# One layer of a Trainium2 decoder kernel: scores in two column groups, value products in two row groups

## Chip, cores and metric

One Trainium2 chip, one core. The metric is device time in microseconds for one execution of the whole program. Inputs stay in HBM until the program loads them.

## What is computed

The reference is a stack of four blocks over `x` of 16 batches, 64 positions and 512 features. Each block adds an attention and a feed-forward part to `x`, each after a layer norm. Counted from one, the third block's attention is the one that the change touches:

```python
x = x + _L0_xattn_ref(_layernorm(x), ctx, ...);  x = x + _L0_ffn_ref(_layernorm(x), ...)
x = x + _L1_xattn_ref(...);                      x = x + _L1_ffn_ref(...)
x = x + _L2_xattn_ref(_layernorm(x), ctx, mask, q_proj_w, k_proj_w, v_proj_w, o_proj_w, q_norm_w, k_norm_w)
x = x + _L2_ffn_ref(...)
x = x + _L3_xattn_ref(...);                      x = x + _L3_ffn_ref(...)

def _L2_xattn_ref(...):                  # 32 heads, 8 key/value heads, head size 128
    q = rmsnorm(x @ q_proj_w.T by head)  # 64 queries of each batch
    k = rmsnorm(ctx @ k_proj_w.T by kv head);  v = ctx @ v_proj_w.T by kv head   # 64 keys of each batch
    scores = q @ k.T / sqrt(128) + mask
    out = softmax(scores) @ v
    return out @ o_proj_w.T
```

## The kernel before

One program with one instruction stream per engine, ordered by hand; semaphores tie them together. `attention(l, ...)` is written once and used for three layers, `L1`, `L2` and `L3`. A step `n` of a layer handles one tile `t` of 128 tokens (`NB = 2` batches of 64 positions) for one key/value head with its `HG = 4` query heads. `L2` has 8 such heads and 8 tiles, so 64 steps, and it alone has `tiles = 1`: its keys are 64 per batch (`l.keys = 64`), both batches in one 128-row tile. `L1` and `L3` have 128 keys per batch (`tiles = 2`).

Within a full step TensorE does, in this order: `project(n + 2)` (first the kv products into `ps["kv"]`, then q into `ps["q"]`), `transpose_qk(n + 1)`, `transpose_p(n)`, `project_out(n - 1)` into `ps["y"]`, `scores(n + 1)`, `values(n)`.

- `scores` (line 643): four fp32 products, one for each pair of heads and batch. Stationary are 128 columns of `qT` (two heads of 64 queries), moving are the 64 keys of that batch. The fp32 product is issued as two instructions. Result: 128 rows by 256 columns in `ps["s"]`.
- VectorE applies mask, maximum and subtraction (`score_rest`, lines 1588 and 1594), ScalarE the exponential, VectorE the normalisation (`probs`).
- `transpose_p` (line 658): two transposes put the probabilities into `ps["pT"][:, 0:256]`, keys of batch 0 on rows 0 to 63 and of batch 1 on rows 64 to 127.
- ScalarE copies that into `pTh` (fp32r, the high part) and VectorE subtracts it into `pTl` (the low part). For `L2` both lie block-diagonally in 128x512: the batch-0 block in columns 0 to 255, the batch-1 block in 256 to 511, zeros elsewhere. The zeros are written once by four memsets at the layer's start (line 1644).
- `values` (lines 370 to 372, `passes`): three products, high by high, low by high and high by low parts, with 128 stationary columns of `v` and 512 moving columns of `pTh` or `pTl`, into `ps["oT"]`.
- `oT_out` (ScalarE, line 774) and `oT_rest` (VectorE, line 1267) split `ps["oT"]` into `oTh` and `oTl`, reordered by head; `project_out` multiplies them with the output weights, and VectorE adds `ps["y"]` to `X` (`x_update`).

On VectorE the order of a full step is: `score_rest(n)`, `oT_rest(n - 1)`, `probs(n)`, `v_rest(n + 2)`, `sum_squares(n + 2)`, `kT_out(n + 1)`, `pT_rest(n)`, `hats(n + 2)`, `x_update(n - 1)`. On ScalarE: `oT_out(n - 1)`, `exps(n)`, `v_and_squares(n + 2)`, `qT_out(n + 1)`, `pT_out(n)`, then a piece of weight preparation. GpSimd computes `rnorm` between `sum_squares` and `hats`.

`windowed_attention`, the attention of the first layer, contains `head_sum` (line 427): fp32 products with 32 stationary columns whose results go to rows 0, 32, 64 or 96 of one bank. Line 531 (`gates_T`) transposes 64 columns in one feed-forward part.

Of the kernel before, what the change touches and what calls it, by code (L numbers as in the profile page):

```python
# [20 lines left out]
F32 = mybir.dt.float32  # L21
# [3 lines left out]
P = 128  # L25
D = 512
KD = D // P
B, S = 16, 64
T = B * S // P
HG = 4  # L30
NB = 2
# [39 lines left out]
def build(nc, a):  # L71
# [16 lines left out]
    with ExitStack() as ctx:  # L88
        used = nc.sbuf_usable_end - nc.sbuf_bytes_remaining

        def at(name, shape, dt, offset):

            n = int(np.prod(shape[1:])) * 4
            return nc.alloc_sbuf_tensor_at(name, shape, dt, offset=offset), offset + (n + 31) // 32 * 32
# [54 lines left out]
        qT, o = at("qT", [P, HG * P], F32, o)  # L149
        kT, o = at("kT", [P, 2 * P], F32, o)  # L150
# [7 lines left out]
        pTh, o = at("pT_hi", [P, 4 * P], F32R, o)  # L158
        pTl, o = at("pT_lo", [P, 4 * P], F32R, o)
        oTh, o = at("oT_hi", [P, 4 * P], F32R, o)  # L160
        oTl, o = at("oT_lo", [P, 4 * P], F32R, o)
# [64 lines left out]
        ps = {}  # L226
# [5 lines left out]
        def sem(name):  # L232
            if name not in sems:
                sems[name] = ctx.enter_context(nc.semaphore(name))
            return sems[name]
# [26 lines left out]

        e_bank = lambda j: ps[("s", "pT", "oT")[j % 3]]
        out_bank = lambda t: ps[("s", "pT", "oT", "y")[t % 4]]

        def lr_bank(t, cols):

            return ps["kT"][:, 256 * t:256 * t + cols] if t < 2 else ps[("s", "pT")[t % 2]][:, 0:cols]
# [93 lines left out]
        def _(pe):  # L362
# [3 lines left out]
            def passes(out, groups):  # L366

                n = len(groups)
                for k, (sh, sl, mh, ml) in enumerate(groups):
                    pe.matmul(out, sh, mh, start=(k == 0), stop=False)  # L370
                    pe.matmul(out, sh, ml, start=False, stop=False)  # L371
                    last = pe.matmul(out, sl, mh, start=False, stop=(k == n - 1))  # L372
                return last
# [222 lines left out]
            def attention(l, phase, fill):  # L596

                d, cols = l.d, l.cols
# [35 lines left out]
                def scores(n):  # L634

                    pe.wait_ge(sem("qT_ev"), n + 1)
                    pe.wait_ge(sem("kT_ev"), n + 1)
                    pe.wait_ge(sem("ssub"), n)
                    
                    for hp in range(2):  # L640
                        for b in range(NB):
                            c = (hp * NB + b) * l.keys
                            last = pe.matmul(ps["s"][:, c:c + l.keys], qT[0:d, (b * 2 + hp) * P:(b * 2 + hp + 1) * P],  # L643
                                             kT[0:d, b * l.keys:(b + 1) * l.keys], start=True, stop=True)
                    last.then_inc(sem("s_mm"), 1)

                def transpose_p(n):
                    pe.wait_ge(sem("prob"), n + 1)
                    pe.wait_ge(sem("pT_lo"), n)
                    if l.tiles == 2:  # L650
                        for b in range(NB):
                            for hp in range(2):
                                c = (hp * NB + b) * P
                                last = pe.transpose(ps["pT"][:, (b * 2 + hp) * P:(b * 2 + hp + 1) * P],
                                                    sc[:, c:c + P], ident[:, :])
                    else:
                        for hp in range(2):
                            last = pe.transpose(ps["pT"][:, hp * P:(hp + 1) * P], sc[:, hp * P:(hp + 1) * P],
                                                ident[:, :])
                    last.then_inc(sem("pT_mm"), 1)  # L660

                def values(n, v):
                    pe.wait_ge(sem("pT_lo"), n + 1)
                    pe.wait_ge(sem("v_lo"), n + 1)
                    pe.wait_ge(sem("oT_lo"), n)
                    if l.tiles == 2:
                        for b in range(NB):
                            c = slice(b * 2 * P, (b + 1) * 2 * P)
                            last = passes(ps["oT"][0:d, c], [(vh[v][:, b * d:(b + 1) * d], vl[v][:, b * d:(b + 1) * d],
                                                              pTh[:, c], pTl[:, c])])  # L670
                    else:
                        last = passes(ps["oT"][0:d, :], [(vh[v][:, 0:d], vl[v][:, 0:d], pTh[:, :], pTl[:, :])])
                    last.then_inc(sem("av_mm"), 1)

                def project_out(n, t, slot, g, spare=0):
# [28 lines left out]
                for i in range(0, l.groups // 2):  # L704
                    for s in range(2 * T):
                        n = i * (2 * T) + (n0 + s)
# [62 lines left out]
        def _(act):  # L769
# [3 lines left out]
            def copy(out, in_):  # L773
                return act.activation(out, in_, ACT.Copy)  # L774
# [149 lines left out]
            def attention(l, f, phase):  # L924
                d = l.d
# [27 lines left out]
                def pT_out(n):  # L953
                    act.wait_ge(sem("pT_mm"), n + 1)
                    act.wait_ge(sem("av_mm"), n)
                    if l.tiles == 2:
                        copy(pTh[:, :], ps["pT"][:, :]).then_inc(sem("pT_hi"), 1)
                    else:
                        for b in range(NB):
                            last = copy(pTh[b * S:(b + 1) * S, b * 2 * P:(b + 1) * 2 * P],  # L960
                                        block_of(b))
                        last.then_inc(sem("pT_hi"), 1)

                def block_of(b):

                    return ps["pT"][b * S:(b + 1) * S, 0:2 * P]

                by_head = lambda v: v[0:d, :].rearrange("p (h b q) -> p b h q", h=HG, b=NB)
                from_batch = lambda v: v[0:d, :].rearrange("p (b h q) -> p b h q", b=NB, h=HG)

                def oT_out(n):
                    act.wait_ge(sem("av_mm"), n + 1)
                    act.wait_ge(sem("y_mm"), n)
                    if not l.packed:
                        copy(by_head(oTh), from_batch(ps["oT"])).then_inc(sem("oT_hi"), 1)
                        return
                    copy(by_head(oTh)[:, :, 0:3], from_batch(ps["oT"])[:, :, 0:3])
                    for c in range(3):
                        last = copy(oTh[d:P, c * P:(c + 1) * P].rearrange("p (b q) -> p b q", b=NB), tail_of(c))
                    last.then_inc(sem("oT_hi"), 1)  # L980
# [17 lines left out]
                for i in range(0, l.groups // 2):  # L998
                    for s in range(2 * T):
                        n = i * (2 * T) + (n0 + s)  # L1000
# [18 lines left out]
                        else:  # L1019
                            qT_out(n + 1)  # L1020
                        pT_out(n)

                        c = s % T - 1
# [232 lines left out]
        def _(dve):  # L1256
# [9 lines left out]
            def sub(out, in0, in1):  # L1266
                return dve.tensor_tensor(out, in0, in1, ALU.subtract)  # L1267
# [260 lines left out]
            def attention(l, norm_w, phase, dequantise=None):  # L1528
                d, keys = l.d, l.keys
# [75 lines left out]

                def pT_rest(n):
                    dve.wait_ge(sem("pT_hi"), n + 1)
                    if l.tiles == 2:
                        sub(pTl[:, :], ps["pT"][:, :], pTh[:, :].bitcast(F32)).then_inc(sem("pT_lo"), 1)
                    else:  # L1610
                        for b in range(NB):
                            c = slice(b * 2 * P, (b + 1) * 2 * P)
                            r = slice(b * S, (b + 1) * S)
                            last = sub(pTl[r, c], ps["pT"][r, 0:2 * P], pTh[r, c].bitcast(F32))
                        last.then_inc(sem("pT_lo"), 1)

                by_head = lambda v: v[0:d, :].rearrange("p (h b q) -> p b h q", h=HG, b=NB)
                from_batch = lambda v: v[0:d, :].rearrange("p (b h q) -> p b h q", b=NB, h=HG)

                def oT_rest(n):  # L1620
                    dve.wait_ge(sem("oT_hi"), n + 1)
                    if not l.packed:
                        sub(by_head(oTl), from_batch(ps["oT"]), by_head(oTh).bitcast(F32)).then_inc(sem("oT_lo"), 1)
                        return
                    sub(by_head(oTl)[:, :, 0:3], from_batch(ps["oT"])[:, :, 0:3], by_head(oTh)[:, :, 0:3].bitcast(F32))
                    for c in range(3):
                        out, hi = [v[d:P, c * P:(c + 1) * P].rearrange("p (b q) -> p b q", b=NB) for v in (oTl, oTh)]
                        last = sub(out, tail_of(c), hi.bitcast(F32))
                    last.then_inc(sem("oT_lo"), 1)
# [7 lines left out]
                    dve.tensor_tensor(X[:, t, :], X[:, t, :], ps["y"][:, :], ALU.add).then_inc(sem("x_add"), 1)  # L1637

                n0 = l.n0
                if l.tiles == 1:  # L1640

                    for v in (pTh, pTl):
                        for b in range(NB):
                            dve.memset(v[b * S:(b + 1) * S, (1 - b) * 2 * P:(2 - b) * 2 * P].bitcast(F32), 0.0)
                for k in range(2):
                    v_rest(n0 + k, k)
                    sum_squares(n0 + k)
# [9 lines left out]
                for i in range(0, l.groups // 2):  # L1657
                    for s in range(2 * T):
                        n = i * (2 * T) + (n0 + s)
# [192 lines left out]
```

## Time and profile before

| | |
|---|---|
| median of 3 runs | 2029.01 us (2028.16 to 2031.01) |
| the profiled execution's own time | 2028.04 us |
| span in that profile | 2026.2 us |
| TensorE matmuls busy | 1961.4 us (97%) |
| TensorE weight loads busy | 1654.8 us (82%) |
| VectorE busy | 1440.7 us (71%) |
| ScalarE busy | 780.2 us (39%) |
| GpSimd busy | 591.9 us (29%) |

The profile is of one execution. PE is TensorE's matmuls, PEld its weight loads, which run beside them. Records of matmuls overlap, since one is still passing through the array when the next begins; the distance of two starts is the cost of the first, not the length of its record. A form such as `128*64` means 128 active rows by 64 active columns.

### The profile page before, as it was taken

Reading aid. Unit: us, or ns where it says so; the run is one execution under the profiler, and the core shown is the slowest. Engines: PE = TensorE matmul, PEld = TensorE weight load, DVE = VectorE, ACT = ScalarE, POOL = GpSimd, SP = SyncE. Lnnn points to the kernel's source line nnn. Section 1 sums busy time; section 2 is a strip of 40 time slices with the busy share of each in tenths; the row PEclk is TensorE's granted clock in tenths of the full one; section 3 lists DMA queues with packets and bytes.
Section 4 is the critical chain, followed back from the end, with each engine's and each line's share of the span. In section 5 each row is a group of like instructions: output and inputs, shape, how many; then the busy total and the mean of one; then the engine's idle time right before and its main releaser. Section 6 shows DMA issues by size and latency. Waiting matters only on the chain.

```text
span 2026.2 us, 31371 instructions
## 1 busy us (share of the span) xinstructions
PE 1961.4 (97%) x11702; PEld 1654.8 (82%) x11702; DVE 1440.7 (71%) x2824; ACT 780.2 (39%) x1583; POOL 591.9 (29%) x389
## 2 busy tenths in 40 slices
PE   8797899999989999999999998999999999999999
PEld 2133799999868888888888886899999999998987
DVE  7998577777866676776666767566666767676785
ACT  2241533433453444444344333333333333333333
POOL 5895411110032232222222214222221313122212
PEclk9999999999999999999999999999999999999999
DMA  5102100100021011011011001010100101010001
GB/s 145 42 0 47 52 28 19 34 28 3 2 73 38 24 45 38 24 45 37 25 45 37 27 5 62 16 45 16 37 27 27 38 24 42 20 37 27 27 1 42
DMA packets 29765, 68.50 MB, mean 34 GB/s; under 512 B 6192, under 2 KB 7344, under 8 KB 29616
## 3 DMA queue, kind: packets, MB, share of 16 engines
q1 hardware_dynamic: 29232, 65.97, 10.6%
q8 instruction: 95, 1.56, 0.3%
q10 hardware_dynamic: 384, 0.52, 0.1%
q14 instruction: 54, 0.44, 0.1%
HBM read 60.13 MB, written 2.10 MB: 31 GB/s over the span
## 4 chain that ended last, share of the span: by engine, by line
PE 84%; DVE 6%; POOL 4%; issue 3%; ACT 1%; DMA 0%; DVEq 0%; POOLq 0%; ACTq 0%
PE ps_y L370 7%; PE ps_y L372 7%; PE ps_y L371 7%; PE ps_q L370 7%; PE ps_q L372 7%; PE ps_q L371 7%; PE ps_s L643 6%; PE ps_kv L372 6%; PE ps_kv L371 6%; PE ps_kv L370 6%; PE ps_qT L628 3%; POOL pv_prod L1199 3%; PE ps_oT L370 2%; PE ps_oT L372 2%; PE ps_oT L371 2%
## 5 line engine op out<-in xcount | busy, mean ns | idle before, releaser
L1141 POOL TENSOR_TENSOR rnorm<-meansq,mhalf 128x5 f32<-128x5 f32 (+1 forms) x128 | 159.2, 1244 | 959.1 <-DVE meansq L1548 959.1
L1544 DVE TENSOR_REDUCE sumsq<-squares 128x5 f32<-128x640 f32 (+1 forms) x128 | 113.5, 887 | 286.7 <-ACT squares L940 286.7
L370 PE MATMUL ps_kv<-wqkv_hi,hT_hi 128*128 128x256 f32 (+1 forms) x1024 | 287.1, 280 | 1.5 <-DVE qk_hat L1563 1.5
L774 ACT ACTIVATE oT_hi<-ps_oT 128x512 fp32r<-128x512 f32 (+2 forms) x256 | 117.9, 461 | 442.5 <-PE ps_oT L372 441.3
L372 PE MATMUL ps_kv<-wqkv_hi,hT_lo 128*128 128x256 f32 (+1 forms) x1024 | 287.3, 281 | 0.0
L371 PE MATMUL ps_kv<-wqkv_lo,hT_hi 128*128 128x256 f32 (+1 forms) x1024 | 286.9, 280 | 0.0
L370 PE MATMUL ps_y<-wo_hi,oT_hi 128*128 128x512 f32 x608 | 253.4, 417 | 3.3 <-DVE oT_lo L1267 3.2
L370 PE MATMUL ps_q<-wqkv_hi,hT_hi 128*128 128x512 f32 (+1 forms) x640 | 246.9, 386 | 0.0
L372 PE MATMUL ps_q<-wqkv_hi,hT_lo 128*128 128x512 f32 (+1 forms) x640 | 245.7, 384 | 0.0
L371 PE MATMUL ps_q<-wqkv_lo,hT_hi 128*128 128x512 f32 (+1 forms) x640 | 245.5, 384 | 0.0
L372 PE MATMUL ps_y<-wo_hi,oT_lo 128*128 128x512 f32 x608 | 240.6, 396 | 0.0
L371 PE MATMUL ps_y<-wo_lo,oT_hi 128*128 128x512 f32 x608 | 240.1, 395 | 0.0
L1097 POOL TENSOR_TENSOR wqkv_lo<-stage,wqkv_hi 128x768 fp32r<-128x768 f32 (+3 forms) x88 | 147.2, 1676 | 237.7 <-ACT wqkv_hi L774 237.7
L370 PEld LDWEIGHTS ps_kv<-wqkv_hi,hT_hi 128*128 128x128 f32 x1024 | 196.7, 192 | 5.2 <-issue 2.3
L371 PEld LDWEIGHTS ps_kv<-wqkv_lo,hT_hi 128*128 128x128 f32 x1024 | 197.1, 192 | 2.5
L372 PEld LDWEIGHTS ps_kv<-wqkv_hi,hT_lo 128*128 128x128 f32 x1024 | 197.0, 192 | 0.0
L940 ACT ACTIVATE squares<-ps_q 128x512 f32<-128x512 f32 x128 | 76.6, 598 | 282.5 <-PE ps_q L372 282.5
L643 PEld LDWEIGHTS ps_s<-kT,qT 128*128 128x128 f32 (+1 forms) x1280 | 167.2, 191 | 17.4 <-ACT qT L774 3.4
L643 PE MATMUL ps_s<-kT,qT 128*128 128x64 f32 (+2 forms) x1280 | 165.5, 272 | 2.8 <-ACT qT L774 1.5
L1267 DVE TENSOR_TENSOR oT_lo<-ps_oT,oT_hi 128x512 fp32r<-128x512 f32 (+2 forms) x256 | 132.9, 519 | 23.1 <-ACT oT_hi L774 20.5
L372 PEld LDWEIGHTS ps_q<-wqkv_hi,hT_lo 128*128 128x128 f32 x640 | 124.6, 195 | 20.4
L370 PEld LDWEIGHTS ps_q<-wqkv_hi,hT_hi 128*128 128x128 f32 x640 | 125.2, 196 | 14.6
(317 smaller groups left out, 4147.3 us busy)
## 6 DMA issues: line engine op xcount, KB each, us to landing
stage<-in_l_qkv SPq DMA_DIRECT2D x64, 384.0 KB, 3.0
stage<-in_l_o SPq DMA_DIRECT2D x36, 512.0 KB, 3.7
stage<-in_l_qkv SPq DMA_DIRECT2D x16, 288.0 KB, 2.8
v_by_head<-v_padded SPq DMA_DIRECT2D x32, 66.0 KB, 2.3
ctxn<-in_ctx SPq DMA_DIRECT2D x8, 256.0 KB, 5.2
x<-in_x SPq DMA_DIRECT2D x4, 512.0 KB, 7.4
ctxT<-in_ctxT SPq DMA_DIRECT2D x1, 2048.0 KB, 7.9
out_x<-x SPq DMA_DIRECT2D x8, 256.0 KB, 2.0
```

Source lines behind the costliest of these rows:

```text
L370: pe.matmul(out, sh, mh, start=(k == 0), stop=False)
L371: pe.matmul(out, sh, ml, start=False, stop=False)
L372: last = pe.matmul(out, sl, mh, start=False, stop=(k == n - 1))
L628: pe.transpose(ps["qT"][0:d, h * P:(h + 1) * P], hat[:, h * d:(h + 1) * d], ident[:, :])
L643: last = pe.matmul(ps["s"][:, c:c + l.keys], qT[0:d, (b * 2 + hp) * P:(b * 2 + hp + 1) * P], kT[0:d, b * l.keys:(b + 1) * l.keys], start=T ...
L774: return act.activation(out, in_, ACT.Copy)
L940: act.activation(sq[:, 0:HG * d], ps["q"][:, 0:HG * d], ACT.Square).then_inc(sem("squared"), 1)
L1097: return pool.tensor_tensor(out, in0, in1, ALU.subtract)
L1141: pool.tensor_tensor(rs[:, 0:k], ms[:, 0:k], mhalf[:, 0:k], ALU.pow).then_inc(sem("rnorm"), 1)
L1199: pool.tensor_tensor(even[:, :, :], even[:, :, :], odd[:, :, :], ALU.add).then_inc(sem("pair"), 1)
L1267: return dve.tensor_tensor(out, in0, in1, ALU.subtract)
L1544: dve.tensor_reduce(ss[:, 0:nq], sq[:, 0:nq * d].rearrange("p (h c) -> p h c", h=nq), AX.X, ALU.add)\
```

## The change

Only the layer with `tiles = 1` (`L2`) changes its work.

- Each of the four score products is cut into two with 64 stationary columns (one head each). They write rows 0 to 63 and rows 64 to 127 of `ps["s"]`, and so use two different column groups of the array.
- The block-diagonal layout goes. `pTh` and `pTl` hold 128x256; each value product becomes two, one on rows 0 to 63 (batch 0) into `ps["oT"][:, 0:256]`, one on rows 64 to 127 (batch 1) into `ps["pT"][:, 256:512]`, another bank.
- ScalarE and VectorE handle pT in one instruction instead of two, and oT in two instead of one.
- The four memsets go.
- `transpose_p` waits also for `oT_lo` of the step before, because its bank now holds a part of that step's result.

```diff
+        def batch_oT(b):
+            return ps["oT"][:, 0:2 * P] if b == 0 else ps["pT"][:, 2 * P:4 * P]
...
-                            last = pe.matmul(ps["s"][:, c:c + l.keys], qT[0:d, (b * 2 + hp) * P:(b * 2 + hp + 1) * P],
-                                             kT[0:d, b * l.keys:(b + 1) * l.keys], start=True, stop=True)
+                            heads = 2 if l.tiles == 1 else 1
+                            m = P // heads
+                            for r in range(0, P, m):
+                                q = (b * 2 + hp) * P + r
+                                last = pe.matmul(ps["s"][r:r + m, c:c + l.keys], qT[0:d, q:q + m],
+                                                 kT[0:d, b * l.keys:(b + 1) * l.keys], start=True, stop=True)
...
                     pe.wait_ge(sem("pT_lo"), n)
+                    if l.tiles == 1:
+                        pe.wait_ge(sem("oT_lo"), n)
...
-                        last = passes(ps["oT"][0:d, :], [(vh[v][:, 0:d], vl[v][:, 0:d], pTh[:, :], pTl[:, :])])
+                        for st_, mv_, first, end in ((vh, pTh, True, False), (vh, pTl, False, False),
+                                                     (vl, pTh, False, True)):
+                            for b in range(NB):
+                                r = slice(b * S, (b + 1) * S)
+                                last = pe.matmul(batch_oT(b), st_[v][r, 0:d], mv_[r, 0:2 * P], start=first, stop=end)
...
-                        for b in range(NB):
-                            last = copy(pTh[b * S:(b + 1) * S, b * 2 * P:(b + 1) * 2 * P],
-                                        block_of(b))
-                        last.then_inc(sem("pT_hi"), 1)
+                    n_p = l.tiles * 2 * P
+                    copy(pTh[:, 0:n_p], ps["pT"][:, 0:n_p]).then_inc(sem("pT_hi"), 1)
...
+                    if l.tiles == 1:
+                        for b in range(NB):
+                            last = copy(by_head(oTh)[:, b], batch_oT(b).rearrange("p (h q) -> p h q", h=HG))
+                        last.then_inc(sem("oT_hi"), 1)
+                        return
...
-                            last = sub(pTl[r, c], ps["pT"][r, 0:2 * P], pTh[r, c].bitcast(F32))
-                        last.then_inc(sem("pT_lo"), 1)
+                    n_p = l.tiles * 2 * P
+                    sub(pTl[:, 0:n_p], ps["pT"][:, 0:n_p], pTh[:, 0:n_p].bitcast(F32)).then_inc(sem("pT_lo"), 1)
...
+                    if l.tiles == 1:
+                        for b in range(NB):
+                            last = sub(by_head(oTl)[:, b], batch_oT(b).rearrange("p (h q) -> p h q", h=HG),
+                                       by_head(oTh)[:, b].bitcast(F32))
+                        last.then_inc(sem("oT_lo"), 1)
+                        return
...
-                if l.tiles == 1:
-                    for v in (pTh, pTl):
-                        for b in range(NB):
-                            dve.memset(v[b * S:(b + 1) * S, (1 - b) * 2 * P:(2 - b) * 2 * P].bitcast(F32), 0.0)
```

## Rows read from the trace of the kernel before

**Rows 1.** The page: busy time by engine, the chain that ended last.
```profile
PE 1961.4 (97%) x11702; PEld 1654.8 (82%) x11702; DVE 1440.7 (71%) x2824; ACT 780.2 (39%) x1583; POOL 591.9 (29%) x389
...
PE 84%; DVE 6%; POOL 4%; issue 3%; ACT 1%; DMA 0%; DVEq 0%; POOLq 0%; ACTq 0%
```

**Rows 2.** Sums by stage: the third layer's stretch, busy us (and instructions) by engine.
```profile
core 0: us, PE busy (x) PEld busy (x) DVE busy (x) ACT busy (x) POOL busy (x), PEclk, DMA share, GB/s
...
605.00:1196.00 591.00, 588.55 (x3379) 513.11 (x3378) 409.07 (x1011) 246.28 (x549) 165.01 (x113) 1.00 0.11 33
```

**Rows 3.** Timeline of PE, one step: start us, us from first start to last end.
```profile
803.24 0.40 PE L372 MATMUL ps_y<-wo_hi,oT_lo 128*128 128x512 f32 x1
803.48 1.00 PE L643 MATMUL ps_s<-kT,qT 128*128 128x64 f32 x8
804.29 0.48 PE L370 MATMUL ps_oT<-pT_hi,v_hi 128*128 128x512 f32 x1
804.61 0.40 PE L371 MATMUL ps_oT<-pT_lo,v_hi 128*128 128x512 f32 x1
...
805.08 0.28 PE L370 MATMUL ps_kv<-wqkv_hi,hT_hi 128*128 128x256 f32 x1
...
809.88 0.38 PE L658 MATMUL ps_pT<-ident,scores 128*128 128x128 f32 x2
...
812.89 1.00 PE L643 MATMUL ps_s<-kT,qT 128*128 128x64 f32 x8
```

**Rows 4.** The same, narrowed to the scores' first 0.1 us.
```profile
803.48 0.33 PE L643 MATMUL ps_s<-kT,qT 128*128 128x64 f32 x2
```

**Rows 5.** Timeline of PEld (weight loads) in that step.
```profile
803.25 1.09 PEld L643 LDWEIGHTS ps_s<-kT,qT 128*128 128x128 f32 x8
804.26 0.19 PEld L370 LDWEIGHTS ps_oT<-pT_hi,v_hi 128*128 128x128 f32 x1
804.37 0.19 PEld L371 LDWEIGHTS ps_oT<-pT_lo,v_hi 128*128 128x128 f32 x1
```

**Rows 6.** The score matmuls of the third layer: duration ns min/median/max, first and last start.
```profile
L643 PE MATMUL ps_s<-kT,qT x512: 218/275/294, 604.9 to 1197.1; 128*128 128x64 f32 x171
```

**Rows 7.** Timeline of PE: products of 136 columns in a feed-forward part.
```profile
206.53 0.28 PE L370 MATMUL ps_s<-f_hi,hT_hi 128*128 128x136 f32 x1
206.65 0.28 PE L371 MATMUL ps_s<-f_lo,hT_hi 128*128 128x136 f32 x1
```

**Rows 8.** Timeline of PE: 32-column products of the first layer, four column groups.
```profile
60.05 0.63 PE L427 MATMUL ps_y<-prods,head_sum 128*32 128x512 f32 x3 [0.68 <-DVE prods L1339]
60.07 0.62 PE L427 MATMUL ps_y<-prods_of_first,head_sum 128*32 128x512 f32 x1
...
60.51 0.60 PE L427 MATMUL ps_y<-prods,head_sum 128*32 128x512 f32 x3
```

**Rows 9.** Timeline of PEld: the weight loads of those products' first pass.
```profile
60.05 0.12 PEld L427 LDWEIGHTS ps_y<-prods,head_sum 128*32 128x32 f32 x3 [1.59 <-DVE prods L1339]
60.07 0.11 PEld L427 LDWEIGHTS ps_y<-prods_of_first,head_sum 128*32 128x32 f32 x1
```

**Rows 10.** Timeline of PE: transposes of 64 columns after full-width ones.
```profile
570.69 0.66 PE L389 MATMUL ps_kv<-ident,xn 128*128 128x128 f32 x4
571.18 0.60 PE L531 MATMUL ps_qT<-ident,gated 128*64 128x128 f32 x4
```

**Rows 11.** Timeline of DVE (VectorE) in the same step as rows 3.
```profile
801.96 0.85 DVE L1267 TENSOR_TENSOR pT_lo<-ps_pT,pT_hi 64x256 fp32r<-64x256 f32 x2
803.16 0.29 DVE L1563 TENSOR_TENSOR qk_hat<-ps_kv,rnorm 128x128 f32<-128x128 f32 x1 [0.35 <-POOL rnorm L1141]
805.91 0.69 DVE L1267 TENSOR_TENSOR oT_lo<-ps_oT,oT_hi 128x512 fp32r<-128x512 f32 x1
```

**Rows 12.** Timeline of DVE at the start of the third layer.
```profile
595.84 0.29 DVE L1267 TENSOR_TENSOR v_lo<-ps_kv,v_hi 128x128 fp32r<-128x128 f32 x1
596.67 0.82 DVE L1544 TENSOR_REDUCE sumsq<-squares 128x5 f32<-128x640 f32 x1 [0.53 <-ACT squares L940]
```

More of the change, by code:

```diff
@@ L955, in pT_out @@
                     act.wait_ge(sem("av_mm"), n)
-                    if l.tiles == 2:
-                        copy(pTh[:, :], ps["pT"][:, :]).then_inc(sem("pT_hi"), 1)
-                    else:
-                        for b in range(NB):
-                            last = copy(pTh[b * S:(b + 1) * S, b * 2 * P:(b + 1) * 2 * P],
-                                        block_of(b))
-                        last.then_inc(sem("pT_hi"), 1)
-                def block_of(b):
-                    return ps["pT"][b * S:(b + 1) * S, 0:2 * P]
+                    n_p = l.tiles * 2 * P
+                    copy(pTh[:, 0:n_p], ps["pT"][:, 0:n_p]).then_inc(sem("pT_hi"), 1)
                 by_head = lambda v: v[0:d, :].rearrange("p (h b q) -> p b h q", h=HG, b=NB)
@@ L1607, in pT_rest @@
                     dve.wait_ge(sem("pT_hi"), n + 1)
-                    if l.tiles == 2:
-                        sub(pTl[:, :], ps["pT"][:, :], pTh[:, :].bitcast(F32)).then_inc(sem("pT_lo"), 1)
-                    else:
-                        for b in range(NB):
-                            c = slice(b * 2 * P, (b + 1) * 2 * P)
-                            r = slice(b * S, (b + 1) * S)
-                            last = sub(pTl[r, c], ps["pT"][r, 0:2 * P], pTh[r, c].bitcast(F32))
-                        last.then_inc(sem("pT_lo"), 1)
+                    n_p = l.tiles * 2 * P
+                    sub(pTl[:, 0:n_p], ps["pT"][:, 0:n_p], pTh[:, 0:n_p].bitcast(F32)).then_inc(sem("pT_lo"), 1)
                 by_head = lambda v: v[0:d, :].rearrange("p (h b q) -> p b h q", h=HG, b=NB)
@@ L1639, in attention @@
                 n0 = l.n0
-                if l.tiles == 1:
-                    for v in (pTh, pTl):
-                        for b in range(NB):
-                            dve.memset(v[b * S:(b + 1) * S, (1 - b) * 2 * P:(2 - b) * 2 * P].bitcast(F32), 0.0)
                 for k in range(2):
```

## Prediction

> **What bounds the kernel now.** I read the page first, then the sums by stage, then one step of the third layer on each engine. On the page, matmuls take 97% of the span and 84% of the chain that ended last [rows 1]. In the third layer alone, 605 to 1196 us, PE is busy 588.55 of 591.00 us at a granted clock of 1.00 (the 2.4 GHz level), VectorE 409.07 and ScalarE 246.28 [rows 2]. Busy matmuls overlap, so the cost of a piece is read from starts: the time from its first matmul's start to the next piece's. In the step shown, scores start at 803.48 and those of the next step at 812.89, 9.41 us later [rows 3]. The layer's 512 score instructions (eight a step, so 64 steps) start from 604.9 to 1197.1 us [rows 6]; by 63 steps that is 9.40 on average, so every step runs at that pace and TensorE sets it.
>
> Inside the step I read what each piece waits for.
>
> Scores: eight instructions of 64 columns, two for each of four products (fp32 goes in two passes). The first two are recorded from 803.48 over 0.33 us [rows 4]; with a record of about 0.275 the second starts 0.053 after the first. All eight span 1.00 us [rows 3], so the last starts 0.725 after the first: the other six starts are (0.725 - 0.053)/6 = 0.112 apart. Eight loads of 128 columns span 1.09 with records of about 0.19, hence one every 0.9/7 = 0.13 with the first one early, and the two value loads that follow are 0.11 apart [rows 5]. So the stream of 64 columns needs 0.053 and the load of 128 columns 0.111: scores are bound by their loads, twice over.
>
> Values: three products of 512 columns. The first is recorded at 804.29 but the next starts 0.32 later, and from there the next two take 0.47, 0.235 each [rows 3]: the first stood some 0.08 for its load, which was issued only at 804.26 [rows 5]. So I count scores as 803.48 to 804.37 = 0.89 (eight loads at 0.111) and values as 804.37 to 805.08 = 0.71. Together 1.60 us of 9.41.
>
> **The change part by part.**
>
> Scores: each product becomes two of 64 stationary columns, one per half of the array's columns. A load is now 64 columns, 0.111/2 = 0.056 by the proportion, and the stream stays 0.053, so each half has eight instructions 0.056 apart. What decides is whether the halves run side by side. The first layer shows it for four column groups: three 32-column products, each recorded at about 0.62, lie within 0.63 us, and one of a fourth group starts at 60.07 [rows 8]; the loads of all four start within 0.02 us [rows 9], though each holds 32 columns, by the proportion 0.028. The next pass starts at 60.51, again three of the four within 0.02 [rows 8]. A pass of 512 columns streams for 8 x 0.053 = 0.43, so the first pass ran from about 60.08: all four loads were done then, 0.03 after they began. So neither streams nor loads of different column groups queue behind each other, and issue costs about 0.007 per pair. Sixteen pairs need 0.11 us of issue, less than they take. Scores: seven pitches of 0.056, then the values' first load of 0.119 (below) instead of 0.111: 0.39 + 0.12 = 0.51. Saved: 0.38 a step. Were the halves to run one behind the other, 16 x 0.056 = 0.89, nothing saved.
>
> Values: three products of 128 rows and 512 columns, half of whose rows are zeros, become six of 64 rows and 256 columns, in the two halves of the array's rows and two PSUM banks. A product of 256 columns with a 128-column load takes 0.1185: products of only 136 columns start 0.12 apart [rows 7], so that is the load's pace, and 256 columns stream in 0.11, half of the 512 that take at most 0.235 with their load hidden. Side by side: 3 x 0.1185 = 0.36, saved 0.35. One behind the other: 6 x 0.1185 = 0.71, nothing saved. No row here has two row groups; the nearest are the column groups of [rows 8, 9], so I take side by side and keep the other end as a rival. Sum of both: 0.73 a step.
>
> Switches: after the change PE goes per step from full array to column halves, to row halves, to full array. The nearest row is a run of four 64-column transposes after four full-width ones. Four span 0.60 and two of the full-width kind 0.38 [rows 10, 3], so one costs 0.11 and four 0.44; the run begins 0.49 after the start of the four before it. That is a switch at 0.05 at most, but these sit at column 0 and may not count as another layout, so it is the lower end. The upper end: the array runs empty and the next load is not hidden. A 512-column record is 0.40 against a pitch of 0.235 [rows 3], a tail of 0.165; a load record is 0.19 [rows 5]. With 64-column loads at 0.19 - 0.056 = 0.13, three switches cost 3 x 0.165 + 0.13 + 0.19 + 0.19 = 1.00, less the 0.12 already counted as exposed: 0.88. I take a value near the lower end: no tail, but the scores' first load (0.056) and that of kv (0.119) no longer under the product before them, 0.17. The Trainium skill has a rule against the change here (TensorEngine Tiling (Array Packing), Key Properties): changing the tiling mode drains the engine. By that rule the upper end is the likelier, by the row the lower; no run yet shows a true switch.
>
> Evictions: ScalarE and VectorE each do one pT operation over 128x256 instead of two over 64x256, and two oT operations instead of one; at 246 and 409 of 591 us busy [rows 2] neither is the bound. On the path to values the pT part only gets earlier: pT_lo now ends at 802.81 (801.96 + 0.85), 1.5 us before values [rows 11, 3]. oT_lo ends at 806.60 and its first reader on PE starts at 809.88 [rows 11, 3].
>
> The new wait, transpose_p for oT_lo: behind it in PE's queue stand project_out, scores and values. It costs nothing: VectorE computes oT_rest(n-1) ahead of probs(n), and transpose_p already waits for the latter.
>
> The four memsets stand ahead of v_lo at the layer's start; the sum of squares behind it stands 0.53 us for ScalarE anyway [rows 12], so removing them gives 0.
>
> Next late: hat_k for the next projection ends 803.45, kv starts at 805.08 [rows 11, 3]; 0.73 off the time between still leaves 0.9. So PE stays the bound at 8.7 to 8.9 us a step.
>
> Sum: the first step's scores are followed by a standing wait for the hats, and the last steps hang on latencies; I count 62 of 64 steps. 62 x (0.73 - 0.17) = 62 x 0.56 = 34.7 us off the profiled run's 2028.04 (0.97 below the median of the runs): 1993.3.
>
> **The rivals.**
>
> A, row halves do not overlap, scores do: saved 0.38 - 0.17 to 0.38, that is 13 to 24 us: 2004 to 2015. For it: no row shows row groups, and loads set the pace. Against: column groups load side by side.
>
> B, switches cost half of their upper end (0.3 to 0.65): 62 x 0.08 to 62 x 0.43 saved, 2001 to 2023.
>
> C, full drains: 0.88 a step against 0.73, 62 x 0.15 = 9 us lost: 2037, slower than before. It decides from 0.73 a step, about 0.24 a switch. If in addition one part does not overlap, 62 x 0.5 = 31 us lost, 2059. For it: a change of layout three times in each of 64 steps. Against: the pitch in [rows 10].
>
> D, nothing overlaps and switches are free: the groups queue one behind the other at the same total of load columns: 2026 to 2030. Against it stands [rows 8].
>
> **How the numbers follow.** Forecast (both parts overlap, switches 0 to 0.3): 1983 to 2002, chance 0.52. A 0.14, B 0.11, D 0.08, C 0.15. Within 0.2% (4 us, about what a measurement of this kernel can tell from no change) lies D alone. Faster 0.52 + 0.14 + 0.11 = 0.77, same 0.08, slower 0.15. The range leaves out C and some of D: from 1980 (64 steps at 0.73 give 1981) to 2028.
>
> **What the profile would show.** Scores: 16 instructions of 128*64, in two interleaved sequences each about 0.056 apart; values: six of 64*128, starting in pairs. From the first score to the first kv product about 1.05 us instead of 1.60, and a step of 8.85. A gap before the first score, the first value or the first kv product is the price of a switch. If values start one every 0.12, A holds; if the scores' sixteen starts take 0.9, D. The forecast fails if the switches together cost over 0.3 a step, or if PE begins to stand for hats or pT_lo.

## The result and the profile after

The changed kernel takes 2016.11 us (median of five, 2015.91 to 2017.54). Four runs of the kernel before, made beside it, took 2028.16 to 2031.68 us with a median of 2030.01; a fifth took 6271.24 us, which nothing on record explains, and is left out. The ratio is 0.9934 with a 95% interval of 0.9923 to 0.9944, so 0.66% of the time went, some 13 us: faster, as forecast, but less than half of the 35 us forecast. The time lies within the stated range, 1980 to 2028, but that range was wide enough to hold rivals A and B as well.

The gain lies in the third layer and nowhere else. From its first to its last score instruction it took 592.2 us [rows 6]; now:

```profile
L651 PE MATMUL ps_s<-kT,qT x1024: 222/222/271, 605.2 to 1184.2; 128*64 128x64 f32 x171
```

that is 579.0 us, 13.2 less. TensorE is still the bound. Sums by stage, columns as in [rows 2]:

```profile
605.00:1184.00 579.00, 575.91 (x4080) 478.64 (x4080) 382.50 (x1012) 222.17 (x550) 164.80 (x113) 1.00 0.11 34
```

The clock is granted in full (1.00) as before. A step on PE, to be laid beside [rows 3]:

```profile
808.48 0.40 PE L376 MATMUL ps_y<-wo_hi,oT_lo 128*128 128x512 f32 x1
808.80 0.69 PE L651 MATMUL ps_s<-kT,qT 128*64 128x64 f32 x16
809.42 0.38 PE L686 MATMUL ps_oT<-pT_hi,v_hi 64*128 64x256 f32 x1
809.42 0.38 PE L686 MATMUL ps_pT<-pT_hi,v_hi 64*128 64x256 f32 x1
809.64 0.27 PE L686 MATMUL ps_oT<-pT_lo,v_hi 64*128 64x256 f32 x1
809.64 0.27 PE L686 MATMUL ps_pT<-pT_lo,v_hi 64*128 64x256 f32 x1
809.76 0.28 PE L686 MATMUL ps_oT<-pT_hi,v_lo 64*128 64x256 f32 x1
809.76 0.28 PE L686 MATMUL ps_pT<-pT_hi,v_lo 64*128 64x256 f32 x1
809.97 0.39 PE L374 MATMUL ps_kv<-wqkv_hi,hT_hi 128*128 128x256 f32 x1
810.20 0.28 PE L375 MATMUL ps_kv<-wqkv_lo,hT_hi 128*128 128x256 f32 x1
...
818.00 0.69 PE L651 MATMUL ps_s<-kT,qT 128*64 128x64 f32 x16
```

and its weight loads, beside [rows 5]:

```profile
808.25 0.19 PEld L376 LDWEIGHTS ps_y<-wo_hi,oT_lo 128*128 128x128 f32 x1
808.80 0.55 PEld L651 LDWEIGHTS ps_s<-kT,qT 128*64 128x64 f32 x16 [0.37 <-issue]
809.42 0.18 PEld L686 LDWEIGHTS ps_oT<-pT_hi,v_hi 64*128 64x128 f32 x1
809.42 0.18 PEld L686 LDWEIGHTS ps_pT<-pT_hi,v_hi 64*128 64x128 f32 x1
809.53 0.19 PEld L686 LDWEIGHTS ps_oT<-pT_lo,v_hi 64*128 64x128 f32 x1
...
809.97 0.19 PEld L374 LDWEIGHTS ps_kv<-wqkv_hi,hT_hi 128*128 128x128 f32 x1
```

What to see there:

- The step is 818.00 - 808.80 = 9.20 us, 0.21 less than 9.41. About 62 such steps make 13 us, the whole result.
- Both halves run side by side, in both parts. Sixteen score instructions take 0.69 from first start to last end where eight took 1.00; the value products start in pairs, and so do their loads.
- Between the pieces the array is empty. The last product of `project_out` (y) starts at 808.48; before, the scores followed 0.24 behind [rows 3], and their first load had gone ahead under it, at 803.25 for a product at 803.48 [rows 5]. Now the first score load starts only at 808.80, 0.32 behind. The last value pair starts at 809.76 and streams for about 0.11; the kv load starts at 809.97, 0.10 after that. Before, the first loads of the scores and of kv ran under the product ahead of them ([rows 5] and the line below); now each piece begins with a load in the open: the second value pair starts 0.22 behind the first, the third only 0.12 behind the second, and the second kv product starts 0.23 behind the first instead of 0.12.

The kv load of the kernel before, 0.23 ahead of its product at 805.08 [rows 3]:

```profile
804.85 0.20 PEld L370 LDWEIGHTS ps_kv<-wqkv_hi,hT_hi 128*128 128x128 f32 x1
```

### The profile page after: what moved, and what is told of

The parts are those of the page before. It is cut to its first block, busy times and chain, and to the rows that moved or that the text cites. A ratio compares the mean times of both kernels' runs of the same rounds, so it can differ in the third digit from the quotient of the medians.

```text
span 2014.3 us, 32776 instructions
## 1 busy us (share of the span) xinstructions
PE 1948.0 (97%) x12406; PEld 1619.2 (80%) x12406; DVE 1412.1 (70%) x2820; ACT 755.4 (38%) x1583; POOL 592.3 (29%) x389
## 4 chain that ended last, share of the span: by engine, by line
PE 83%; DVE 7%; POOL 5%; issue 3%; ACT 1%; DMA 0%; DVEq 0%; POOLq 0%; ACTq 0%
PE ps_y L374 7%; PE ps_y L376 7%; PE ps_y L375 7%; PE ps_q L374 7%; PE ps_q L376 7%; PE ps_q L375 7%; PE ps_kv L374 6%; PE ps_kv L376 6%; PE ps_kv L375 6%; PE ps_s L651 6%; PE ps_qT L632 3%; POOL pv_prod L1209 3%; PE ps_pT L664 2%; PE ps_oT L686 2%; PE ps_kT L634 1%
## 5 line engine op out<-in xcount | busy, mean ns | idle before, releaser
L374 PE MATMUL ps_kv<-wqkv_hi,hT_hi 128*128 128x256 f32 (+1 forms) x1024 | 294.4, 287 | 1.8 <-DVE qk_hat L1573 1.8
L788 ACT ACTIVATE oT_hi<-ps_oT 32x128 fp32r<-32x128 f32 (+3 forms) x256 | 104.2, 407 | 445.7 <-PE ps_oT L376 276.8
L651 PEld LDWEIGHTS ps_s<-kT,qT 128*64 128x64 f32 (+2 forms) x1792 | 135.3, 160 | 34.8 <-issue 23.0
L651 PE MATMUL ps_s<-kT,qT 128*64 128x64 f32 (+2 forms) x1792 | 145.2, 248 | 2.8 <-ACT qT L788 1.5
L375 PEld LDWEIGHTS ps_q<-wqkv_lo,hT_hi 128*128 128x128 f32 x640 | 124.9, 195 | 14.5
```

What stands on the lines that cost most here:

```text
L651: last = pe.matmul(ps["s"][r:r + m, c:c + l.keys], qT[0:d, q:q + m], kT[0:d, b * l.keys:(b + 1) * l.keys], start=True, stop=True)
```

## The experiments

**Theory.** A change of layout (full array, column halves, row halves) costs the time in which the array runs empty, about 0.10 us from the end of the last stream to the next load, and the load behind it in the open. Three such changes a step eat most of what the halves give. **Rival.** There is no price of changes; each part simply gains less than was worked out, and the parts add up.

**Each part alone.** The score part alone:

```diff
-                            last = pe.matmul(ps["s"][:, c:c + l.keys], qT[0:d, (b * 2 + hp) * P:(b * 2 + hp + 1) * P],
-                                             kT[0:d, b * l.keys:(b + 1) * l.keys], start=True, stop=True)
+                            for r in range(0, P, m):          # m = 64 in the third layer
+                                q = (b * 2 + hp) * P + r
+                                last = pe.matmul(ps["s"][r:r + m, c:c + l.keys], qT[0:d, q:q + m],
+                                                 kT[0:d, b * l.keys:(b + 1) * l.keys], start=True, stop=True)
```

> The kernel before with the score part alone: two column groups for scores, value products and all evictions as before. In the changed kernel the first weight load after a change of layout starts about 0.10 us after the last product's stream has ended, and the load itself is then in the open. Theory (a price for each change of layout: about 0.10 us empty plus one load in the open, whatever the parts): y to column scores starts 0.093 later than before, the eight pitches take 0.46 plus 0.05 for the first load, then full-width values wait 0.10 plus 0.107 after the last score's stream; values 0.71 as before. Step 9.41 - 0.08 = 9.33 us, 5 us of the total saved. Rival (no price of changes; each part has a cost of its own, and the parts add up): this kernel and the value part alone together save the 0.21 us a step of the full change, about 0.105 each: 9.31. Prediction as written (changes at 0.17 a step together): 9.41 - 0.38 + 0.17 or less = at most 9.20.

The value part alone is the changed kernel with this edit undone.

> The changed kernel with the score part undone: value products in two row groups, scores full-width as before. Theory (a price for each change of layout): full-width scores to row values 0.10 empty plus 0.107 load, 0.09 more than before; values 3 x 0.1155 = 0.35 instead of 0.71; row values to full-width kv 0.207 instead of 0: 0.09 - 0.36 + 0.21 = -0.07, step 9.35, 4 us of the total saved. The savings of the two parts alone then add up to 0.15, less than the 0.21 of both, because together they share the change in the middle: three changes instead of four. Rival (each part with a cost of its own): the two alone add up to 0.21, this one about 0.105, step 9.31.

Measured: scores alone 2022.27 us, ratio 0.9967 (0.9956 to 0.9978); values alone 2030.94 us, ratio 1.0012 (1.0003 to 1.0021). PE of the kernel with scores alone:

```profile
801.85 0.40 PE L372 MATMUL ps_y<-wo_hi,oT_lo 128*128 128x512 f32 x1
802.17 0.69 PE L647 MATMUL ps_s<-kT,qT 128*64 128x64 f32 x16
802.79 0.50 PE L370 MATMUL ps_oT<-pT_hi,v_hi 128*128 128x512 f32 x1
...
811.51 0.69 PE L647 MATMUL ps_s<-kT,qT 128*64 128x64 f32 x16
```

and with values alone:

```profile
804.26 1.00 PE L647 MATMUL ps_s<-kT,qT 128*128 128x64 f32 x8
805.19 0.38 PE L682 MATMUL ps_oT<-pT_hi,v_hi 64*128 64x256 f32 x1
...
805.53 0.27 PE L682 MATMUL ps_oT<-pT_hi,v_lo 64*128 64x256 f32 x1
...
805.74 0.39 PE L374 MATMUL ps_kv<-wqkv_hi,hT_hi 128*128 128x256 f32 x1
...
813.67 1.00 PE L647 MATMUL ps_s<-kT,qT 128*128 128x64 f32 x8
```

The steps shown are 9.34 and 9.41 us: 0.07 and nothing saved, against 0.21 by both together. The layer's stretch from first to last score takes in every step: 586.4 us (605.4 to 1191.8) for scores alone, 5.8 less than before, and 591.8 (605.8 to 1197.6) for values alone, 0.4 less. Over 62 steps that is 0.09 and 0.01 a step, 0.10 together, where the whole change saved 13.2 us, 0.21 a step. The rival falls, since the parts do not add up; the theory said they would fall short because each alone pays two changes and both together three, not four. Its number for values alone was too kind (9.35). Most of the 0.06 lies behind the full-width scores: their last instruction starts 0.725 after the first, at 804.985, and the value load at 805.19 is 0.20 behind it, where the theory had 0.053 of stream and 0.10 of empty array. The last section comes back to this 0.05. The ratio of values alone, 0.12% over 1, is not in this stretch, which is 0.4 us shorter than before; what it comes from is open.

**The price by itself.** To the kernel before, one extra product a step is added ahead of the scores; the scores overwrite its result. First at full width, then at half the columns:

```diff
                     pe.wait_ge(sem("ssub"), n)
+                    if l.tiles == 1:
+                        pe.matmul(ps["s"][:, 0:64], qT[0:d, 0:P], kT[0:d, 0:64], start=True, stop=True)         # dummy_full
+                        pe.matmul(ps["s"][64:128, 0:64], qT[0:d, 64:128], kT[0:d, 0:64], start=True, stop=True) # dummy_col_hi
```

(one of the two lines in each kernel)

These kernels and all that follow ran once each. What is compared is the step in the trace, which repeats some 60 times; the median step of each trace lies within 0.02 us of the one given here.

> The kernel before with one extra full-width fp32 product (128 stationary, 64 moving columns) per step of the third layer, ahead of the scores; its result is overwritten. The yardstick for the next one: two more loads of 128 columns at 0.111, step 9.41 + 0.22 = 9.63 by every theory.

> The kernel before with one extra fp32 product of 64 stationary columns into rows 64 to 127 (the second column group) per step of the third layer, ahead of the full-width scores; its result is overwritten. Theory (price for each change of layout): 0.093 until the first load starts, 0.056 load, 0.058 first and 0.053 second pass, then 0.10 empty and 0.111 load in the open: + 0.47, step 9.88. Rival (no price of changes): two loads of 64 columns, + 0.11 to + 0.17, step 9.52 to 9.58, less than the full-width one.

Full width:

```profile
808.45 0.39 PE L372 MATMUL ps_y<-wo_hi,oT_lo 128*128 128x512 f32 x1
808.68 0.33 PE L640 MATMUL ps_s<-kT,qT 128*128 128x64 f32 x2
808.85 1.06 PE L644 MATMUL ps_s<-kT,qT 128*128 128x64 f32 x8
...
818.28 0.33 PE L640 MATMUL ps_s<-kT,qT 128*128 128x64 f32 x2
```

Half the columns:

```profile
804.45 0.40 PE L372 MATMUL ps_y<-wo_hi,oT_lo 128*128 128x512 f32 x1
804.78 0.33 PE L640 MATMUL ps_s<-kT,qT 128*64 128x64 f32 x2
805.04 1.10 PE L644 MATMUL ps_s<-kT,qT 128*128 128x64 f32 x8
...
814.62 0.33 PE L640 MATMUL ps_s<-kT,qT 128*64 128x64 f32 x2
```

The full-width product adds 0.19 (step 9.60), the half-width one, with half the weights to load, adds 0.43 (step 9.84). Two changes of layout cost at least 0.24 more than the work they stand around; the rival, 9.52 to 9.58, is out. The empty time shows again: 0.33 instead of 0.23 behind y.

**What counts as a change.** The same product is put into the first column group, then on the rows of either row group, then one into each column group at once. Last comes a transpose of 64 columns, the kind of row that the prediction had taken for a switch.

```diff
+  pe.matmul(ps["s"][0:64, 0:64], qT[0:d, 0:64], kT[0:d, 0:64], ...)       # dummy_col_lo
+  pe.matmul(ps["s"][:, 0:64], qT[64:128, 0:P], kT[64:128, 0:64], ...)     # dummy_row_hi
+  pe.matmul(ps["s"][:, 0:64], qT[0:64, 0:P], kT[0:64, 0:64], ...)         # dummy_row_lo
+  pe.matmul(ps["s"][r:r + 64, 0:64], qT[0:d, r:r + 64], kT[0:d, 0:64], ...)  for r in (0, 64)   # dummy_col_both
+  pe.transpose(ps["s"][0:64, 0:P], qT[0:d, 0:64], ident[:, :])            # dummy_transpose
```

> As the run with the extra product of 64 stationary columns, but into rows 0 to 63 (the first column group). If the width of the product decides what layout it is, the two changes are paid again: step 9.84 us, as in that run. If a product that begins at column 0 counts as full-width, only its two short loads are paid: 9.41 + 0.11 to 0.17 = 9.52 to 9.58.

> The kernel before with one extra fp32 product of 64 rows (64 to 127) and 128 stationary columns per step of the third layer, ahead of the full-width scores; its result is overwritten. Theory (price for each change of layout, rows as columns): 0.24 over the full-width extra product's 9.60, as the column one had more, less its shorter loads: 0.093 + 0.111 + 0.111 + 0.053 + 0.10 + 0.111 = 0.58 at most, 0.53 by what the column one measured of its sum: step 9.94. Rival (row groups change without a price): 9.60.

> As the run with the extra product of 64 rows at 64 to 127, but on rows 0 to 63. If the height of the product decides, 9.94 us a step as there; if a product that begins at row 0 counts as full-width, 9.60.

> As the runs with one extra product of 64 stationary columns, but with two, one in each column group. Theory (price per change of layout, the halves run side by side): as one, 9.84 us and 0.01 for the second's issue, step 9.85. If the price belongs to each product: 9.41 + 2 x 0.43 = 10.27. If it is paid once but the halves run one behind the other: 9.84 + 0.12 = 9.96.

> The kernel before with one extra fp32 transpose of 64 columns (128 rows by 64 columns into rows 0 to 63) per step of the third layer, ahead of the full-width scores; its result is overwritten. It is the row that the prediction took for a switch, put where the products stood. Theory (a transpose of 64 columns is no change of layout, and so the row said nothing on the price): 0.109 for its 128 moving columns, step 9.52 us. Rival (every instruction of 64 columns is a change here, and the row of the fourth block's kind was cheap for another reason): 0.093 + 0.056 + 0.109 + 0.10 + 0.111 = 0.47 at most, 0.43 by what the product measured of its sum, step 9.84.

Steps, each the distance of two rows of the extra product on the timeline of PE as above: first column group 802.85 to 812.68, 9.83; rows 64 to 127 805.68 to 815.64 and rows 0 to 63 806.22 to 816.18, 9.96 each; both column groups 804.38 to 814.25, 9.87; transpose 807.35 to 816.83, 9.48. So size decides, not place: 64 columns or 64 rows change the layout even when they begin at 0. The row halves cost 0.36 more than the full-width product with loads of the same 128 columns. The price is paid once for a run of products, and the second half beside the first costs 0.03 at most. The transpose of 64 columns is no change at all. Its load goes out at 807.12, in the same moment as the y product that it would have to wait for:

```profile
807.12 0.39 PE L372 MATMUL ps_y<-wo_hi,oT_lo 128*128 128x512 f32 x1
807.35 0.27 PE L640 MATMUL ps_s<-ident,qT 128*64 128x128 f32 x1
807.45 1.00 PE L644 MATMUL ps_s<-kT,qT 128*128 128x64 f32 x8
```

```profile
807.12 0.11 PEld L640 LDWEIGHTS ps_s<-ident,qT 128*64 128x64 f32 x1
```

**One change more in the changed kernel.** A full-width product between scores and values makes two changes out of the middle one.

```diff
+                    if l.tiles == 1:
+                        pe.matmul(ps["oT"][:, 0:64], qT[0:d, 0:P], kT[0:d, 0:64], start=True, stop=True)
                     if l.tiles == 2:
```

> The changed kernel with one extra full-width fp32 product between scores and value products in each step; its result is overwritten. It makes two changes of layout out of the one in the middle. Theory (price for each change): 0.10 empty, two loads of 0.111, second pass 0.053, 0.15 empty, load 0.107 = 0.63 instead of 0.205: + 0.43, step 9.63. Rival (no price of changes): two loads of 128 columns as in the run with the full-width extra product, + 0.19, step 9.39.

```profile
807.71 0.69 PE L651 MATMUL ps_s<-kT,qT 128*64 128x64 f32 x16
808.32 0.43 PE L677 MATMUL ps_oT<-kT,qT 128*128 128x64 f32 x2
808.69 0.39 PE L688 MATMUL ps_oT<-pT_hi,v_hi 64*128 64x256 f32 x1
...
817.28 0.69 PE L651 MATMUL ps_s<-kT,qT 128*64 128x64 f32 x16
```

The scores start at 807.71 and 817.28, a step of 9.57, 0.37 more than the changed kernel's 9.20, where the same product in the all-full-width kernel cost 0.19. The further change is worth 0.18; the theory's 0.43 was 0.06 too high, since its 0.15 of empty array behind the full-width product holds some 0.05 of that product's own load, which the sum had already (the last section has the rows). The rival's 0.19 is out.

## Why the prediction was wrong in size

- **The bound** was right. PE set every step before and sets it after; from 620 to 1160 us the trace of after has no wait of PE on another engine, so the new wait of `transpose_p` costs nothing there.
- **Scores, side by side**: right. A load of 64 columns was put at 0.056. The sixteen starts lie within 0.69 - 0.22 = 0.47, of which 0.05 is the first load in the open; seven distances of 0.058 between the eight starts of a half make 0.41 of the rest.
- **Values, side by side**: right, though only column groups had been seen. Third pair 0.12 behind the second, as worked out.
- **Switches**: this is the term that was mis-sized. The saving without any price was 0.73 a step, the measured one is 0.21, so the three changes cost 0.52; the sum had 0.17, and the prediction had said that it fails over 0.3. The sum had the loads in the open right in kind (0.056 and 0.119, besides the 0.12 already counted) and the empty array at zero. The empty times are 0.32 - 0.235 = 0.09 ahead of the scores, about 0.10 ahead of the values (the last score starts at about 809.27 and streams 0.053; the load starts at 809.42) and 0.10 ahead of kv: 0.29. With the 0.17 that is 0.46; the 0.06 left is spread over the step, of which the score starts (0.058 apart for 0.056, seven times) are 0.01. What the rest is stays open.
- **Why that value was chosen**: the lower end came from the 64-column transposes of [rows 10], and I took a value near it as the nearest row. The doubt stood in the prediction ("may not count as another layout"), and the run with an extra transpose shows that it was right: for an fp32 transpose 64 columns change nothing, for a product they do. So the row said nothing on the price. The upper end (0.88) was too high by about as much as the value taken was too low: it charged the whole tail of 0.165 at each change, of which 0.09 to 0.10 stands empty, and loads at their whole record. Rival B, with the changes at 0.3 to 0.65, gave 2001 to 2023 and is what happened; it had 0.11.
- The Trainium skill, TensorEngine Tiling (Array Packing), Key Properties, says that changing the tiling mode drains the engine; the traces agree, with 0.09 to 0.10 us of empty array at each change. The Trainium skill, TensorEngine Tiling (Array Packing), Restrictions and Gotchas, rules out transpose mode together with column tiling for fp32 input; the transpose's step of 9.48 agrees. Read together they take [rows 10] out of the argument.
- **Evictions, memsets, next late**: as said, nothing of them is on the path. VectorE has 382.50 us in 579.00.
- Rivals A and D fell with the pairs of starts, C because the three changes cost 0.52 where it counted 0.88.

The saving of the full change is best read as 0.09 for scores alone, 0.01 for values alone, and 0.11 for the change of layout that the two, next to each other, share.

## What to carry to other kernels

Products on half of the array pay only if they save more than the two changes of layout around them: here a pair of changes around one product cost 0.24 to 0.36 us, as much as two to three weight loads of 128 columns. So put all such work next to each other, and count the changes per step before counting what the halves save. And a row that bounds a cost must be of the same kind of instruction: a transpose is not a product.

## What was not expected of the hardware

- A product of 64 rows or 64 columns changes the layout wherever it lies, but 96 does not: in `L1` the kernel before goes from 128 rows to 96 rows and on to 96 columns, and the scores follow 0.24 behind y, as the full-width ones of the third layer do [rows 3].

```profile
305.50 0.40 PE L372 MATMUL ps_y<-wo_hi,oT_lo 128*128 128x512 f32 x1
305.74 1.06 PE L643 MATMUL ps_s<-kT,qT 96*128 96x128 f32 x8
306.55 0.36 PE L370 MATMUL ps_oT<-pT_hi,v_hi 128*96 128x256 f32 x1
306.75 0.28 PE L371 MATMUL ps_oT<-pT_lo,v_hi 128*96 128x256 f32 x1
```

- Row halves load side by side too: the loads of both start within 0.01 us (809.42 and 809.42, 809.53 and 809.53).
- The next load stands at the same place at every change, if it is laid beside the end of the last product's record: 0.07 us before it. That holds behind column halves (808.80 + 0.69, load at 809.42), behind row halves (809.76 + 0.28, load at 809.97), behind full-width scores (804.26 + 1.00, load at 805.19) and behind the 512 columns of y (808.48 + 0.40, load at 808.80; 0.08 in these rounded rows), and in every one of the nine kernels that change layout. The ends of matmul records are modelled, so the 0.07 is a distance within the profile.
- This also accounts for the 0.05 above. The records of full-width scores last 0.275 [rows 6] where those of the halves last 0.222. In the trace of before the loads of these scores start 0.11 apart and each record opens 0.055 behind the start of its own load, so some 0.05 of such a record is still its load. Read so, the array is empty for 0.09 to 0.10 behind them too, as behind y and the halves. The extra products on row halves fit: their last records are 0.272 long as well, and there too 0.20 lies between the last start and the next load. No run varies this by itself.
- A form with 64x64 tiles for both parts, which might spare the middle change, was not tried.
